# Q computed with tokens in the partitions, its normaliser by VectorE, and the FFN rows copied by ScalarE and added by GpSimd, in a linear-attention and FFN kernel

## The diff under test

Q is computed for one tile of 128 tokens with the tokens in the partitions (two halves of 512 channels). VectorE multiplies it by the sum of K, which lies transposed in a bank of PSUM, sums each head, adds 1e-6 and takes the reciprocal; GpSimd multiplies Q by it; a DMA transposes Q for the projection. The denominator matmuls and ScalarE's Ln and Exp go. ScalarE copies the FFN's result from PSUM to SBUF and GpSimd adds it to x, for all tiles but the last three. The boundary evicts the merged matrix in eight pieces of 1,024 columns instead of sixteen of 512. Left out here are declarations, two helpers and parts of the tail.

```diff
@@ -196,18 +195,26 @@
     def sqs(i):
         return sqb[:, (i % 2) * 512:(i % 2 + 1) * 512]
 
-    def lnz(i):
-        return vt[:, (i % 2) * 1024:(i % 2 + 1) * 1024].bitcast(F32)
+
+    def qtm(n):
+        return wv[:, (n % 4) * D:(n % 4 + 1) * D]
+
+    def qT(n):
+        return wv[:, (4 + n % 4) * D:(5 + n % 4) * D]
 
 
     def ffc(n):
-        return vt[:, (n % 2) * 2048:(n % 2 + 1) * 2048].bitcast(F32)
-
-    def zb(i):
-        return vt[:, 2048 + (i % 2) * 512:2048 + (i % 2 + 1) * 512]
-
-    def qs(i):
-        return wv[:, (i % 8) * 512:(i % 8 + 1) * 512]
+        return lnT[:].bitcast(F32).rearrange("p (c i) -> p c i", c=8)[:, :, 128 * (n % 2):128 * (n % 2 + 1)]
+
+    def zs(n):
+        return zr[:, (n % 4) * 16:(n % 4 + 1) * 16]
+
+
+    qk = vt[:, 0:2048].bitcast(F32)
+    ksb = kvp[2].bitcast(BF16)
+
+    def heads(ap):
+        return ap.rearrange("p (b k) -> p b k", k=64)
 
     def lnT_tile(c, n):
...
@@ -282,9 +304,22 @@
         e.wait_ge(kvm, NT)
         e.dma_start(out=bp_bc, in_=bp_d.unsqueeze(0).broadcast_to([128, D])).then_inc(bia, 16)
         e.dma_start(out=bf_bc, in_=bf_d.unsqueeze(0).broadcast_to([128, D])).then_inc(bia, 16)
-        e.wait_ge(mcm, 16)
+        def store(n):
+            e.dma_start(out=out_d[128 * n:128 * (n + 1), :], in_=xs2(n)).then_inc(sto[n % 8], 16)
+
+        def q_transpose(n):
+            if n >= 4:
+                e.wait_ge(mmm, 2 * (n - 3))
+            e.wait_ge(qzd, n + 1)
+            e.dma_start_transpose(out=qT(n).rearrange("p (c i) -> p c i", c=8),
+                                  in_=qtm(n)).then_inc(qtr[n % 4], 16)
+
+        q_transpose(0)
+        e.wait_ge(mcm, 8)
         for n in range(4, 8):
             load(n, xs2(n), n)
+        q_transpose(1)
+        q_transpose(2)
 
 
         for n in range(1, NT + 3):
@@ -294,21 +329,22 @@
                 e.wait_ge(xq, n)
                 e.dma_start_transpose(out=xdT(n - 1).rearrange("p (c i) -> p c i", c=8),
                                       in_=xds(n - 1)).then_inc(xtr[(n - 1) % 3], 16)
-            if 2 <= n < NT - 3:
-                e.wait_ge(rs2, n - 1)
-                e.dma_start(out=out_d[128 * (n - 2):128 * (n - 1), :],
-                            in_=xs2(n - 2)).then_inc(sto[(n - 2) % 8], 16)
-            if n >= 3 and n + 5 < NT:
-                e.wait_ge(sto[(n - 3) % 8], 16 * ((n - 3) // 8 + 1))
-                load(n + 5, xs2(n + 5), (n + 5) % 8)
-        for n in range(NT - 5, NT - 2):
-            e.wait_ge(rsp, n - NT + 6)
-            e.dma_start(out=out_d[128 * n:128 * (n + 1), :], in_=xs2(n)).then_inc(sto[n % 8], 16)
-        e.wait_ge(rs2, NT - 4)
-        e.dma_start(out=out_d[128 * (NT - 2):128 * (NT - 1), :],
-                    in_=xs2(NT - 2)).then_inc(sto[6], 16)
+            if n + 2 < NT:
+                q_transpose(n + 2)
+            if 3 <= n < NT - 1:
+                e.wait_ge(rsp, n - 2)
+                store(n - 3)
+            if n >= 4 and n + 4 < NT:
+                e.wait_ge(sto[(n - 4) % 8], 16 * ((n - 4) // 8 + 1))
+                load(n + 4, xs2(n + 4), (n + 4) % 8)
+
+        e.wait_ge(rsp, NT - 3)
+        store(NT - 4)
+        for n in range(NT - 3, NT - 1):
+            e.wait_ge(rs2, n - NT + 4)
+            store(n)
         for h in range(2):
-            e.wait_ge(rs2, NT - 3 + h)
+            e.wait_ge(rs2, 3 + h)
             e.dma_start(out=out_d[128 * (NT - 1):128 * NT, 512 * h:512 * (h + 1)],
                         in_=xs2(NT - 1)[:, 512 * h:512 * (h + 1)]).then_inc(sto[7], 16)
         for s in range(8):
@@ -348,53 +384,35 @@
             m.then_inc(kvm, 1)
 
 
-        def q_chunk(i):
-            st, p = divmod(i, 4)
-            if i >= 2:
-                e.wait_ge(qsq, i - 1)
+        def q_half(u):
+            n, h = divmod(u, 2)
+            if u >= 2:
+                e.wait_ge(qsq, u - 1)
             else:
-                e.wait_ge(ksq, 2 * NT - 1 + i)
-            for j in range(2):
-                for c in range(8):
-                    m = e.matmul(mm[i % 2][:, 256 * j:256 * (j + 1)],
-                                 w_cols(wq, c, 128 * (2 * p + j), 128),
-                                 lnT[:, c * NTOK + st * 256:c * NTOK + (st + 1) * 256],
-                                 start=(c == 0), stop=(c == 7), skip_group_check=True)
+                e.wait_ge(ksq, 2 * NT - 1 + u)
+            for c in range(8):
+                m = e.matmul(mm[h], lnT_tile(c, n), w_cols(wq, c, 512 * h),
+                             start=(c == 0), stop=(c == 7))
             m.then_inc(qmm, 1)
 
-        def den(i):
-            e.wait_ge(qex, i + 1)
-            if i >= 1:
-                e.wait_ge(zln, i)
-            for j in range(2):
-                k = 2 * (i % 4) + j
-                m = e.matmul(kvp[2][:, 256 * j:256 * (j + 1)], ksbd[:, 128 * k:128 * (k + 1)],
-                             qs(i)[:, 256 * j:256 * (j + 1)], start=True, stop=True,
-                             skip_group_check=True)
-            m.then_inc(dmm, 1)
-
-        def merge(i):
-            c, h = i // 2, i % 2
-            bank = (mm[2], mm[3], kvp[0], kvp[1])[i % 4]
-            if i >= 4:
-                e.wait_ge(mcv if i % 2 == 0 else mca, i // 2 - 1)
-            e.matmul(bank, kvT[:, 128 * c:128 * (c + 1)], w_cols(wpv, c, 512 * h),
-                     start=True, stop=True).then_inc(mcm, 1)
+        def merge(c):
+            if c >= 2:
+                merged(e, c - 2)
+            for h in range(2):
+                m = e.matmul(merge_bank(c)[:, 512 * h:512 * (h + 1)], kvT[:, 128 * c:128 * (c + 1)],
+                             w_cols(wpv, c, 512 * h), start=True, stop=True)
+            m.then_inc(mcm, 1)
 
         def proj(n, g):
-            st = n // 2
-            if n > 0:
-                if g == 0:
+            if g == 0:
+                if n > 0:
                     e.wait_ge(rs1, n)
-            elif g == 0:
-                e.wait_ge(mcv, 8)
-            else:
-                e.wait_ge(mca, 8)
+                else:
+                    merged(e, BY_ACT - 1)
+                    merged(e, 7)
+                e.wait_ge(qtr[n % 4], 16 * (n // 4 + 1))
             for c in range(8):
-                if n % 2 == 0 and g == 0 and c % 2 == 0:
-                    e.wait_ge(qzc, 4 * st + c // 2 + 1)
-                o = 256 * (c % 2) + 128 * (n % 2)
-                m = e.matmul(mm[2 + g], qs(4 * st + c // 2)[:, o:o + 128],
+                m = e.matmul(mm[2 + g], qT(n)[:, 128 * c:128 * (c + 1)],
                              w_half(wk, c, g), start=(c == 0), stop=(c == 7))
             m.then_inc(mmm, 1)
 
@@ -404,10 +422,8 @@
                     e.wait_ge(wtr[0], 64)
                     e.wait_ge(wtr[1], 64)
                 e.wait_ge(xtr[n % 3], 16 * (n // 3 + 1))
-                if n == NT - 4:
-                    e.wait_ge(fcp, 1)
-                elif n > 0:
-                    e.wait_ge(rs2, n)
+                if n > 0:
+                    e.wait_ge(fcp, n)
             for c in range(8):
                 m = e.matmul(kvp[g], xdT(n)[:, 128 * c:128 * (c + 1)], w_cols(wd, c, 512 * g),
                              start=(c == 0), stop=(c == 7))
...
@@ -458,35 +474,35 @@
 
         for i in range(4):
             e.wait_ge(wq_s[i], 16)
-        q_chunk(0)
-        q_chunk(1)
+        q_half(0)
+        q_half(1)
         kv_acc(NT - 1)
-        q_chunk(2)
-        q_chunk(3)
+        q_half(2)
         e.wait_ge(kvd, 1)
         transposes(kvbd, ("kv", 0))
-        q_chunk(4)
         e.wait_ge(ksd, 1)
+        for c in range(8):
+            m = e.transpose(ksb[:, 128 * c:128 * (c + 1)], ksr[:, 128 * c:128 * (c + 1)], ident[:])
+        m.then_inc(kst, 1)
+        q_half(3)
         for i in range(4):
             e.wait_ge(wp_s[i], 16)
         tr_evicted(e, use_no[("kv", 0)])
-        for i in range(16):
-            if i % 4 == 0:
-                den(i // 4)
-            merge(i)
-        q_chunk(5)
+        for c in range(4):
+            merge(c)
+        q_half(4)
+        for c in range(4, 8):
+            merge(c)
+        q_half(5)
 
 
 
         for n in range(NT - 2):
-            i = 2 * n + 4
-            if n > 0:
-                q_chunk(i)
-                q_chunk(i + 1)
+            if n + 3 < NT:
+                q_half(2 * n + 6)
+                q_half(2 * n + 7)
             proj(n, 0)
-            den(i)
             proj(n, 1)
-            den(i + 1)
             if n >= 2:
                 ffn(n - 2, 0)
                 ffn(n - 2, 1)
...
@@ -644,19 +655,35 @@
             e.tensor_copy(ks[:, 3 * b:3 * b + w].unsqueeze(2),
                           kvp[b][:, 0:130 * w].rearrange("p (c k) -> p c k", k=130)[:, :, 128:129])
         e.drain()
-        for c in range(8):
-            e.tensor_scalar(ksbd[:, 128 * c:128 * (c + 1)], mask[:], ks[:, c:c + 1], None, ALU.mult)
-        e.drain().then_inc(ksd, 1)
-
-        def normalise_q(i):
-            e.wait_ge(zex, i + 1)
```

(192 more changed lines are left out.)

## The program it belongs to

```python
x = x + attn(_layernorm(x), W_qkv, W_proj, b_proj)     # x: (8, 4096, 1024) float32
x = x + ffn(_layernorm(x), weight, bias)

def attn(x, W_qkv, W_proj, b_proj):                    # 16 heads of 64
    qkv = (x @ W_qkv.T).reshape(B, N, 3, h, d).transpose(2, 0, 3, 1, 4)
    q, k, v = (qkv[0], qkv[1], qkv[2])
    q = jnp.exp(-0.5 * jnp.square(q))
    k = jnp.exp(-0.5 * jnp.square(k))
    kv = jnp.einsum('bhnd,bhne->bhde', k, v)
    k_sum = k.sum(axis=2)
    z = 1.0 / (jnp.einsum('bhnd,bhd->bhn', q, k_sum) + 1e-06)
    out = jnp.einsum('bhnd,bhde,bhn->bhne', q, kv, z)
    return out.transpose(0, 2, 1, 3).reshape(B, N, C) @ W_proj.T + b_proj

def ffn(x, weight, bias):                              # blocks of 32, fp6 grid with one scale each
    xq, xs = _mx_quantize(x); wq, ws = _mx_quantize(weight)
    return (xq * xs) @ (wq * ws).T + bias
```

## Where the time went without the edit

| | |
|---|---|
| time, median of 3 runs | 642.82 us (638.56 to 644.02) |
| profiled execution | 640.87 us, span of its slowest core 639.3 us |
| TensorE busy | 606.3 us, 95% of the span |
| VectorE busy | 388.5 us, 61% |
| ScalarE busy | 372.1 us, 58% |
| GpSimd busy | 168.4 us, 26% |
| 16 DMA engines, one hardware queue | 36.6% |
| TensorE's share of the chain that ended last | 89% |

### Its profile

One profiled execution on the slowest core, in us unless ns is written; L12 is line 12 of the kernel. 1 busy time (PEld: TensorE's weight loads), 2 busy tenths in 40 slices (PEclk: granted clock), 3 DMA queues, 4 the chain that ended last, 5 costly groups with the idle time before them and its releaser, 6 DMA issues.

```text
span 639.3 us, 11062 instructions; the slowest of 8 cores (632.7 to 639.3 us)
## 1 busy us (share of the span) xinstructions
PE 606.3 (95%) x3560; PEld 337.9 (53%) x3560; DVE 388.5 (61%) x589; ACT 372.1 (58%) x692; POOL 168.4 (26%) x93
## 2 busy tenths in 40 slices
PE   2889999999999999979899999999999999999976
PEld 1344554544444444646566665656565656565532
DVE  4252547655775666463575766666676757575765
ACT  2454013343333433388887777777777778787833
POOL 3100000000000000060535353444434353525444
PEclk9989999999999999989999999999999999999988
DMA  8953409689688644212224343433434342524123
GB/s 193 235 99 132 132 3 193 152 178 198 149 207 191 165 124 142 59 45 112 68 83 146 103 132 116 124 125 111 138 98 150 96 152 86 163 84 132 50 68 132
DMA packets 82953, 80.94 MB, mean 127 GB/s; under 512 B 67408, under 2 KB 67408, under 8 KB 82640
## 3 DMA queue, kind: packets, MB, share of 16 engines
q1 hardware_dynamic: 79872, 68.17, 36.6%
q0 software_dynamic: 3024, 12.06, 10.3%
HBM read 55.57 MB, written 16.78 MB: 113 GB/s over the span
## 4 chain that ended last, share of the span: by engine, by line
PE 89%; DVE 3%; ACT 2%; ACTq 1%; issue 1%; DMA 1%; DVEq 1%; SPq 0%
PE att L335 17%; PE mm L335 17%; PE att L397 17%; PE mm L359 16%; PE ffp L412 15%; PE kvp L371 2%; PE ffp L344 2%; PE tr L321 1%; PE att L497 1%; DMA xr<-x 1%; ACTq L727 1%; PE kvp L344 1%; DMA ln_tm<-xdb 1%; DVE y L589 1%; PE ffp L497 1%
## 5 line engine op out<-in xcount | busy, mean ns | idle before, releaser
L886 POOL TENSOR_TENSOR xr<-xr,kt 128x1024 f32<-128x1024 f32 x32 | 75.4, 2356 | 198.7 <-DVE wv_sb L653 189.3
L397 PE MATMUL att<-wk_sb,wv_sb 128*128 128x512 bf16 x512 | 122.1, 383 | 1.7 <-DVE wv_sb L653 1.7
L359 PE MATMUL mm<-lnT,wq_sb 128*128 128x256 bf16 x1024 | 118.0, 274 | 0.0
L359 PEld LDWEIGHTS mm<-lnT,wq_sb 128*128 128x128 bf16 x1024 | 100.5, 98 | 18.5 <-issue 0.6
L412 PE MATMUL ffp<-wd_sb,ln_tm 128*128 128x512 bf16 x464 | 105.5, 380 | 3.7 <-DMA ln_tm<-xdb 3.7
L335 PE MATMUL mm<-wk_sb,lnT 128*128 128x512 bf16 x448 | 105.6, 388 | 1.9 <-ACT sqb L742 1.9
L666 DVE SCALAR_TENSOR_TENSOR xr<-att,xr 128x1024 f32<-128x1024 f32 x32 | 39.2, 1225 | 110.5 <-PE att L397 110.5
L335 PE MATMUL att<-wv_sb,lnT 128*128 128x512 bf16 x448 | 101.5, 379 | 0.0
L882 POOL TENSOR_TENSOR xr<-xr,kt 128x1024 f32<-128x1024 f32 x32 | 75.6, 2365 | 75.1 <-DMA kt<-bffn 75.1
L575 DVE CAST vt<-att 128x512 bf16<-128x512 f32 x56 | 38.6, 690 | 69.8 <-PE att L335 69.8
L726 ACT ACTIVATE lv<-mv,eps 128x1 f32<-128x1 f32 x32 | 9.3, 292 | 122.5 <-DVE mv L559 122.5
(11 more groups left out here) (99 smaller groups left out, 619.6 us busy)
## 6 DMA issues: line engine op xcount, KB each, us to landing
xr<-x SPq DMA_DIRECT2D x57, 512.0 KB, 4.0
out<-xr SPq DMA_DIRECT2D x31, 512.0 KB, 2.9
l<-wf SPq DMA_DIRECT2D x8, 512.0 KB, 4.8
xr<-x POOLq DMA_DIRECT2D x7, 512.0 KB, 8.5
wk_sb<-wk POOLq DMA_DIRECT2D x4, 512.0 KB, 14.9
wv_sb<-wv POOLq DMA_DIRECT2D x2, 1024.0 KB, 17.8
wq_sb<-wq POOLq DMA_DIRECT2D x4, 512.0 KB, 8.3
xr<-wp POOLq DMA_DIRECT2D x4, 512.0 KB, 7.7
```

The source lines that it names most:

```text
L359: m = e.matmul(mm[i % 2][:, 256 * j:256 * (j + 1)], w_cols(wq, c, 128 * (2 * p + j), 128), lnT[:, c * NTOK + st * 256:c * NTOK + (st + 1) ...
L397: m = e.matmul(mm[2 + g], qs(4 * st + c // 2)[:, o:o + 128], w_half(wk, c, g), start=(c == 0), stop=(c == 7))
L886: e.tensor_tensor(xs2(n), xs2(n), bf_bc, ALU.add).then_inc(xf, 1)
```

## Timing with the edit

The kernel now needs 4.4% more time.

The kernel became slower: 670.24 us median of 4 runs (669.52 to 672.2) against 641.57 us of the kernel before, a ratio of 1.0439 with a 95% interval of 1.0406 to 1.0472. The profiled execution has a span of 668.8 us on its slowest core, 29.5 us more than before.

A forecast was written before the change was run, and what follows sets the result against it. It took a ring of GpSimd work and loads, 11.8 us a round against TensorE's 10.4, to bound the loop: 33 us less slack gives 28, less 14 saved, about 15 us slower, 658 us, range 630 to 670.

The forecast's parts named there:

- TensorE saves 0.44 us a tile by losing the denominator matmuls: Token loop, between projection and FFN: four denominator matmuls a tile go, 0.44 us a tile, 14 us at 32 tiles.
- ScalarE and VectorE stay under 10 us a tile: Token loop: ScalarE loses four passes and gets one, VectorE gets more; both under 10 us, from passes of about 1.2 us.
- GpSimd's amount of work: Token loop: GpSimd's adds plus the multiply of Q make 9.4 us a tile, still under TensorE's 10.4 us.
- TensorE feels the ring through the transpose queued behind the store: SyncE's queue in the token loop: a late FFN add on GpSimd holds up the transpose that TensorE's FFN needs.
- some 5 us of slack: Token loop: TensorE can absorb some 5 us before a late FFN add delays it; lowers the cost from 33 to 28 us.
- the bf16 multiply costs as much as an f32 add: GpSimd's multiply of Q in the token loop: assumed to take 2.36 us, like each of its adds.
- the forecast's other side: GpSimd's multiply takes about half an add, round below 10.6 us, TensorE bounds, 631 us; chance of over 1% faster 0.22.
- the load lands after 4.0 us as before: Load of a tile four further on, issued 0.43 us after the store: takes 4.0 us to land.
- the 11.8 us forecast for a round: Ring of GpSimd and the loads: 4.5 + 3 x 2.36 + 0.2 us for semaphores and drain = 11.8 us.
- the ring costs 28 us over TensorE's own pace: Token loop: some 24 rounds, each 1.4 us over TensorE's 10.4, cost 33 us; less the slack, 28 us.
- 28 less 14 up to 15: Whole kernel: ring cost of 28 us less the 14 us saved on TensorE, taken as about 15 us slower.

## Review

### Why the prediction was right in its mechanism and 12 us short in its size

**The main cause.** The change closed a ring through GpSimd and SyncE's queue: GpSimd's add of the FFN rows, the store of them, the load that stands behind that store in the queue, GpSimd's add of the projection bias to the loaded tile, its multiply of Q, and the next add of FFN rows. The load overwrites the buffer of the tile stored one turn earlier, so it does not need the store that it stands behind; only the order of the queue ties them. The ring takes 12.2 us a tile, where TensorE alone takes 10.36. With only the load moved ahead of the store in the queue, all else as changed (below: the ring opened), the kernel took 626.39 us instead of 670.24, and its turn was 10.36 us. The kernel before took 641.57 us, and 639.96 us beside the kernel with the ring opened and the other trials named here.

**That TensorE saves 0.44 us a tile by losing the denominator matmuls, 14 us in all: right.** The turn that TensorE bounds fell from 10.84 to 10.36 us; 0.04 of these 0.48 us come from the Q matmuls, whose 16 of 512 columns take 3.45 us where 32 of 256 took 3.49. With the ring opened, the kernel was 13.6 us faster than before (626.39 against 639.96).

**That ScalarE and VectorE stay under 10 us a tile: right.** With the ring opened they were busy for 125.6 and 160.2 of 200 us, which is 6.5 and 8.3 us in a turn of 10.36.

**That GpSimd's amount of work is not what slows the kernel, but its place in a ring with the load: right, and shown.** With the FFN bias added to 64 of 1,024 columns GpSimd has 2.0 us less work a tile, beside the ring, and the time was 669.69 us against 670.24, unchanged. With the projection bias added to 512 columns it has 1.1 us less, inside the ring, and the time was 645.97 us.

**That TensorE feels the ring through the transpose queued behind the store, and only after some 5 us of slack: the path right, the slack missed.** TensorE's turns stayed at 10.36 us until the eighth tile and went to a mean of 12.2 us from there; its FFN then waited 26.0 us in a stretch of 200 us for that transpose. But its first wait, of 1.11 us, came when only one round of the ring had run longer than a turn, by 1.1 us (loads issued at 345.91 and 357.34). From the completed row to the start of the FFN there were 4.6 us (357.77 to 362.34), and the transpose has to fit in them. It landed 2.7 us after its issue in the kernel before and with the ring opened, which leaves 1.9 us; it took 5.3 us right behind a load, which leaves nothing.

**That the bf16 multiply costs as much as an f32 add, 2.36 us: missed.** It took 1.90 us, 0.46 us less; the half of an add, with which the forecast's other side had put the time at 631 us, was not reached either. The Trainium skill, page GPSIMD Engine Reference, section 3.1, gives 4,497 ns for an f32 add of two inputs of 2,048 elements, so about 2.25 us for 1,024 as an estimate; the f32 adds here took 2.36 us, 5% more, and the bf16 multiply with its 1.90 us lies below the estimate.

**That the load lands after 4.0 us as before: missed, and this was the larger of the two errors in the round.** It took 4.8 us (median; 4.5 at least, 4.0 before). In the ring two transposes are issued right behind it, at 467.62 and 469.39 for a load at 467.09; before, the next transpose came 8.6 us later. That they are what made it slower was not isolated. The two errors, 0.8 us more and 0.46 us less, partly cancelled; they are most of the difference between the 11.8 us forecast for a round and the 12.2 us measured, so its nearness owes something to luck.

**That the ring costs 28 us over TensorE's own pace (24 rounds of 1.4 us, less 5 of slack): too small, and this is the term that made the forecast 658 and not 670.** Between the kernel as changed and the one with the ring opened, the loop from first to last residual differs by 354.7 - 309.8 = 44.9 us. That is what 24 rounds, each 1.85 us over TensorE's turn, add up to (44.4 us), with nothing given back for slack. Of it, 39 us fell into 21 turns of 12.2 us instead of 10.36, and 6.0 us into the last three turns (30.7 against 24.7 us), which the ring leaves late; 0.9 us of these 6.0 are the granted clock's, since the last projection took 6.23 us in the kernel as changed, where the granted clock had a mean of 0.66 from 640 to 650 us, and 5.30 us with the ring opened, where it had 0.81 from 596 to 605 us; each is a mix of the two levels, 1.2 and 2.4 GHz. In whole times the ring cost 43.9 us (670.24 less 626.39), 16 more than the 28 put. That the forecast missed by 12 only is luck: it started from 642.82 us for the kernel before, which took 639.96 us beside these trials, and it rounded 28 less 14 up to 15.

**The boundary: left out of the sum, and small.** The first residual came at 294.87 us instead of 290.43. The Q halves of the fourth tile, 3.45 us of TensorE, now stand ahead of the first projection, so most of the 4.4 us is work done earlier and not added. No run isolated the boundary.

### What to carry to other kernels

When work moves to an idle engine, do not compare its sum with the period alone: follow what the last instruction of its turn releases, and ask whether that comes back to the engine's next turn. A ring's period is the sum of its links with the transfer's latency in it, and it bounds the loop though no engine in it is full (here GpSimd for 73% and TensorE for 87% of a stretch inside the loop). Where such a ring goes through an in-order queue, look whether an issue stands behind a wait that it does not need: here one swap of two issues was worth 44 us. And count in the slack what the queue does to a transfer's own time: here a transpose behind a load landed 2.6 us later than one without.

### What the runs showed of the hardware

GpSimd's add of two f32 operands took 2.36 us for 1,024 elements per partition, 1.26 us for 512 and 0.32 us for 64. Its multiply of 1,024 bf16 elements by f32 values (one for each 64 of them) to bf16 took 1.90 us; whether that is for the data types or for the repeated operand, no run here shows. The f32 adds kept 2.36 to 2.37 us in the kernel with the ring opened, where VectorE was busy for 80% of the time (160.2 of 200 us) and GpSimd for 86%; in the kernel before, with VectorE at 66% and GpSimd at 43%, they took 2.36 us as well. So no slowing of one by the other shows in these forms. The Trainium skill, page Perfetto Trace Analysis, section GPSIMD Engine Instruction, warns that a GpSimd span is better timed from start to start; here both agree: with the ring opened, an add started at 448.45 us and the next at 450.77, 2.32 us apart, for a listed 2.37.

A load of 512 KB landed after 4.0 us (median) in the kernel before, 0.43 us behind a store and with nothing behind it for 8.6 us; after 4.4 us with the ring opened, where it follows two transposes (2.7 and 1.3 us ahead of it) and the store comes 5.5 us later; and after 4.8 us in the kernel as changed, where it is issued 0.4 us behind the store and two transposes follow it 0.5 and 2.3 us later. The transpose of a quantised row of 128x1024 bf16 landed after 2.7, 2.7 and 5.3 us in the same three kernels.
